# A transformer block with routed experts on one core: scores gathered ahead of the values, attention outputs of both halves in a row, two experts' inputs paired

### What is the reference?

```python
h = patches @ W.T + b
h = h + ssm(layernorm(h))                       # state size 8: scan over the 16 tokens of an image
x = layernorm(h)                                # what follows is added to h: h + ffn(x)
qkv = layer_norm(x, ln1) @ qkv_w + qkv_b
scores = einsum('bhqd,bhkd->bhqk', q, k) / math.sqrt(D)
attn = softmax(where(causal, scores, NEG_INF))
y = einsum('bhqk,bhkd->bhqd', attn, v);  x = x + y @ proj_w + proj_b
# mixture of experts, 8 experts, top 2, capacity 160
logits = layer_norm(x, ln2) @ w_g               # rank in the expert by a cumulative count
xb = einsum('nec,nd->ecd', sec_mask, xf)
h = gelu(einsum('ecd,edf->ecf', xb, fc_w) + fc_b, approximate=False)
out = einsum('ecf,efd->ecd', h, pj_w) + pj_b
y = einsum('nec,ecd->nd', cb_weight, out);  x = x + y
```

### What does the change do?

- Attention: all three groups of scores come first (first heads of half 0, first heads of half 1, last heads), the values' matmuls behind them; on DVE the values are copied behind the three softmaxes. The transposes of both halves come together, then both halves are attended, then both are projected.
- The last layer norm runs its two halves step by step, with no work between them. ACT runs a one-element Exp ahead of the softmax.
- Zero matmuls: fewer around attention, nine new ones ahead of the last norm's transposes.
- State-space layer: C goes to a bank of its own, and the residual matmuls come behind `sz_ready`.
- Experts 0 and 1: the last 64 channels of both are dispatched and multiplied in the two halves of PE at once; `dispatch(2)` moves behind their hidden layer. Gelu takes their halves in turn.
- `TILE` equals `PAIR` (32), so the scores keep their tiles.

```diff
-WARM = dict(patches=8, norm=3, scan=2, ssm_norm=10, router=5, probabilities=2,
-            spreading=6, second_group=3, second_spreading=1, attending=1, slots=9,
-            attention_outputs=5)
-WARM_BETWEEN_GROUPS = (3, 0, 11)
+WARM = dict(patches=8, norm=3, scan=2, ssm_norm=10, router=5, probabilities=1, spreading=2, slots=9,
+            attention_outputs=2, attention_norm=9)
+WARM_BETWEEN_GROUPS = (3, 0, 0)
-H2_BANK = (5, 6, 7, 0)
-PT_BANK = (5, 6, 6, 5)
+H2_BANK = (6, 7, 0, 5)
+PT_BANK = (5, 6, 1, 2)
...
+            nc.scalar.activation(gap[0:1, 0:1], zeros[0:1, 0:1], ACT.Exp)
...
-                for q, (to, side, acc) in enumerate(((2, 0, st_acc), (3, 0, None), (3, 1, c_acc), (4, 0, xrep_acc))):
+                for q, (to, acc) in enumerate(((2, st_acc), (3, b_acc), (5, c_acc), (4, xrep_acc))):
...
             scores_first(0)
             last_queries_and_keys()
-            values(0)
-            values(1)
-            pe.wait_ge(qx_act, 2 * U)
+            pe.wait_ge(qx_act, 2 * HT)
+            pe.wait_ge(kT_dve, 2)
+            scores_first(1)
             causal(2)
             pe.wait_ge(qx_dve, 2)
             pe.wait_ge(kT_act, 1)
             scores_second()
-            pe.wait_ge(kT_dve, 2)
-            scores_first(1)
+            values(0)
+            values(1)
...
-                pe.wait_ge(prob_ready, U + u)
+                pe.wait_ge(prob_ready, U + 1)
...
-                            if (pair, i) == (HEADS // 4, 0):
-                                keep_warm(bank[(6, 3)[u]], WARM["attending"])
...
             keep_warm(bank[3], WARM["probabilities"])
             transpose_probabilities(0)
+            transpose_probabilities(1)
+            keep_warm(bank[3], WARM["spreading"])
             pe.wait_ge(v_ready, 2)
-            keep_warm(bank[3], WARM["spreading"])
             attend(0)
-            keep_warm(bank[6], WARM["second_group"])
-            transpose_probabilities(1)
+            attend(1)
             project_attention(0)
-            keep_warm(bank[1], WARM["second_spreading"])
-            attend(1)
             keep_warm(bank[3], WARM["attention_outputs"])
             project_attention(1)
+            keep_warm(bank[5], WARM["attention_norm"])
             transpose_normalised(2, 0)
...
+            def dispatch_pair():
+                for e in range(2):
+                    pe.wait_ge(oh_ready, NT * (e + 1))
+                    for t in range(NT):
+                        ins = mm(bank[INTO[e]][:, 0:CAP], xs[:, t, 0:P], oh[:, e, t, :], start=(t == 0), stop=(t == NT - 1))
+                ins.then_inc(xb_acc, 1)
+                for t in range(NT):
+                    for e in range(2):
+                        ins = mm(bank[INTO[0]][e * LAST:(e + 1) * LAST, CAP:2 * CAP], xs[:, t, P:D], oh[:, e, t, :],
+                                 start=(t == 0), stop=(t == NT - 1), skip_group_check=True, tile_position=(0, e * LAST))
+                ins.then_inc(xb_acc, 1)
...
-            dispatch(0)
-            dispatch(1)
-            pe.wait_ge(xbT_ready, 2)
+            dispatch_pair()
+            hidden_pair()
             dispatch(2)
-            hidden(0)
-            hidden(1)
             project(0)
...
             shift(0)
             last_queries()
             normalise(0)
+            shift(1)
+            shift(2)
+            normalise(1)
+            normalise(2)
             copy_values(0)
             copy_values(1)
-            shift(2)
-            normalise(2)
-            shift(1)
-            normalise(1)
-            outputs_of_odd_heads(0)
...
+            for u in range(U):
+                outputs_of_odd_heads(u)
...
-            layer_norm(2, x1, add_attention, affine=(QP_L2W, QP_L2B), between=lambda: outputs_of_odd_heads(1))
+            layer_norm(2, x1, add_attention, affine=(QP_L2W, QP_L2B))
```

More of the change, by code:

```diff
@@ L33 @@
 PAIRS = HALF // PAIR
-FIRST, SECOND = P // PAIR, LAST // PAIR
+HT = 2
+TILE = HT * DH
+FIRST, SECOND = P // TILE, LAST // PAIR
 U = 2
@@ L73 @@
 C_OWNER = C_DUMP + J
-C_W = C_OWNER + E + E // QUAD
+C_QM = C_OWNER + E + E // QUAD
+C_W = C_QM + HT
 R_TWIN, R_TOKEN, R_FIRST, R_SHARE = D, D + LAST, D + LAST + 1, D + LAST + 2
@@ L94 @@
 LATE = min(BLOCK_OF[SENT:])
-WARM = dict(patches=8, norm=3, scan=2, ssm_norm=10, router=5, probabilities=2,
-            spreading=6, second_group=3, second_spreading=1, attending=1, slots=9,
-            attention_outputs=5)
-WARM_BETWEEN_GROUPS = (3, 0, 11)
+HALVES = [(e, m) for m in range(2) for e in range(2)] + [(e, m) for e in range(2, E) for m in range(2)]
+WARM = dict(patches=8, norm=3, scan=2, ssm_norm=10, router=5, probabilities=1, spreading=2, slots=9,
+            attention_outputs=2, attention_norm=9)
+WARM_BETWEEN_GROUPS = (3, 0, 0)
 QK_BANK = ((3, 4), (5, 6))
 S_BANK = (1, 2, 5)
-GROUPS = (0, 2, 1)
 T_BANK = (((4, 5), (2, 3)), ((1, 2), (7, 0)), ((1, 2), (5, 6)))
-H2_BANK = (5, 6, 7, 0)
-PT_BANK = (5, 6, 6, 5)
+H2_BANK = (6, 7, 0, 5)
+PT_BANK = (5, 6, 1, 2)
 O_BANK = ((7, 0, 3, 4), (1, 2, 5, 6))
@@ L121, in owners, with hidden_count, inputs_count @@
     return np.stack([np.full(P, e) for e in range(E)] + [e + p // REST for e in range(0, E, QUAD)], axis=1)
+def hidden_count(e, f):
+    return HALVES.index((e, f // (KF // 2))) * (KF // 2) + f % (KF // 2) + 1
+def inputs_count(e):
+    return 2 * max(e, 1) + 1
 def empty_slots():
@@ L148, in constants @@
     c[:, C_OWNER:C_OWNER + BLOCKS] = owners()
+    c[:, C_QM:C_QM + HT] = (p[:, None] // DH % HT == np.arange(HT)) * DH ** -0.5
     return c
@@ L209, in vit_block @@
         hs = conv[:, 0, 0, 0:UN]
-        qbm = sb("qbm", [P, 2])
+        qbm = sb("qbm", [P, HT])
         kT_first = sb("kT_first", [P, N])
@@ L216, in vit_block @@
         flat_hid = hid[:, :, :, :].rearrange("p b f s -> p (b f s)")
-        qx_first = flat_hid[:, 0:2 * N].rearrange("p (b a q) -> p b a q", b=B, a=2)
-        qx_second = flat_hid[:, 2 * N:3 * N].rearrange("p (b a q) -> p b a q", b=UB, a=2)
-        px = flat_hid[:, 3 * N:3 * N + NT * HEADS * 2 * T].rearrange("p (t h a q) -> p t h a q", t=NT, h=HEADS, a=2)
+        qx_first = flat_hid[:, 0:HT * N].rearrange("p (b a q) -> p b a q", b=B, a=HT)
+        qx_second = flat_hid[:, HT * N:(HT + 1) * N].rearrange("p (b a q) -> p b a q", b=UB, a=2)
+        px = flat_hid[:, (HT + 1) * N:(HT + 1) * N + NT * HEADS * 2 * T].rearrange(
+            "p (t h a q) -> p t h a q", t=NT, h=HEADS, a=2)
         v = sb("v", [P, NT, D])
@@ L279, in vit_block @@
         hmask = cst[:, C_HM:C_HM + 2]
+        qmask = cst[:, C_QM:C_QM + HT]
         bmask = cst[:, C_BM:C_BM + 2]
@@ L313, in vit_block @@
         dve_step, pool_step = sem("dve_step"), sem("pool_step")
-        choice_added, xrep_acc, c_acc = sem("choice_added"), sem("xrep_acc"), sem("c_acc")
+        choice_added, xrep_acc, b_acc, c_acc = sem("choice_added"), sem("xrep_acc"), sem("b_acc"), sem("c_acc")
+        cz_ready = sem("cz_ready")
         comb_ready, comb_acc, rest_acc, rest_ready = (sem(n) for n in ("comb_ready", "comb_acc", "rest_acc", "rest_ready"))
@@ L497, in _ @@
                 act.wait_ge(qk_acc, 2 * u + 1)
-                for a in range(2):
+                for a in range(HT):
                     nc.scalar.activation(qx_first[:, u * UB:(u + 1) * UB, a, :],
                                          bank[QK_BANK[u][0]][:, 0:UN].rearrange("p (b q) -> p b q", b=UB),
-                                         ACT.Identity, scale=hmask[:, a:a + 1], bias=qbm[:, a:a + 1]).then_inc(qx_act, 1)
+                                         ACT.Identity, scale=qmask[:, a:a + 1], bias=qbm[:, a:a + 1]).then_inc(qx_act, 1)
+            nc.scalar.activation(gap[0:1, 0:1], zeros[0:1, 0:1], ACT.Exp)
             def exponentials(g):
-                act.wait_ge(shifted, GROUPS.index(g) + 1)
+                act.wait_ge(shifted, g + 1)
                 nc.scalar.activation(prob[:, g, :], prob[:, g, :], ACT.Exp).then_inc(exp_ready, 1)
@@ L524, in outputs_of_even_heads @@
                                          scale=bmask[0:HALF, 0:1]).then_inc(o_ready, 1)
-            for g in GROUPS:
+            for g in range(U + 1):
                 exponentials(g)
[L528 to L532, removed]
+            for t in range(NT):
+                if t != NT - 2:
+                    spread_probabilities(t)
+            for u in range(U):
+                outputs_of_even_heads(u)
             nc.scalar.activation(gap[0:1, 0:1], zeros[0:1, 0:1], ACT.Sigmoid)
@@ L549, in _, with gelu @@
                                      scale=(1.0, -1.0)[k]).then_inc(wgt_ready, 1)
[L550 to L561, removed]
+            def gelu(e, m):
+                act.wait_ge(fc_acc, HALVES.index((e, m)) + 1)
+                if e >= HB:
+                    act.wait_ge(pj_acc, QUAD + 1)
+                if e - HB >= QUAD:
+                    act.wait_ge(pj_acc, len(OUTPUTS))
+                for n in range(KF // 2):
+                    f = m * KF // 2 + n
+                    nc.scalar.activation(
```

(83 more changed lines are left out.)

### Where does the old version spend its time?

How to read it: one execution, slowest core, us unless ns; L and a number is a source line. 1 busy time by engine, 2 the same in 40 slices (tenths; PEclk the granted TensorE clock), 3 DMA queues, 4 the chain that set the end, 5 groups by cost and what they waited for, 6 DMA issues and landing times.

```text
span 136.0 us, 3398 instructions
## 1 busy us (share of the span) xinstructions
PE 123.9 (91%) x1437; PEld 92.7 (68%) x1437; DVE 61.9 (46%) x207; ACT 40.4 (30%) x101; POOL 26.0 (19%) x31
## 2 busy tenths in 40 slices
PE   6999599988999965999898799999999999999991
PEld 2788286554555652356464399888998888899880
DVE  2006847927724374317576873401460154261562
ACT  0041115671532611423622400261405501615000
POOL 0001300000895000000220077700007152020000
PEclk9999999999999996589999999999999999999999
DMA  3999899998500000000347999929401011004403
GB/s 99 353 304 351 267 362 400 417 500 349 177 0 7 5 5 0 5 0 5 124 158 246 422 422 353 415 92 168 117 0 57 30 36 58 0 0 123 142 0 116
DMA packets 11841, 22.72 MB, mean 167 GB/s; under 512 B 3090, under 2 KB 7875, under 8 KB 11795
## 3 DMA queue, kind: packets, MB, share of 16 engines
q1 hardware_dynamic: 9376, 19.40, 40.2%
q10 hardware_dynamic: 1730, 1.36, 3.5%
q0 software_dynamic: 720, 1.75, 3.5%
HBM read 19.58 MB, written 4.26 MB: 175 GB/s over the span
## 4 chain that ended last, share of the span: by engine, by line
PE 68%; DVE 17%; DMA 5%; issue 4%; ACTq 2%; ACT 2%; POOL 1%; DVEq 0%
PE bank L917 12%; PE bank L897 10%; PE bank L902 6%; PE bank L572 6%; DMA tokw<-in_tok_w 5%; PE bank L864 5%; DVE conv L1071 4%; PE bank L922 3%; PE bank L928 2%; PE bank L815 2%; PE bank L804 2%; PE bank L626 2%; DVE st L999 2%; PE bank L744 2%; DVE xT L1131 2%
## 5 line engine op out<-in xcount | busy, mean ns | idle before, releaser
L559 ACT ACTIVATE hid<-bank,ppt 128x160 f32<-128x160 f32 x48 | 14.6, 402 | 33.3 <-PE bank L902 33.3
L572 PE MATMUL bank<-zeros 128*128 128x512 bf16 x72 | 22.0, 438 | 1.2 <-DVE zeros L1046 1.2
L917 PE MATMUL bank<-pjw,hid 128*128 128x192 f32 x96 | 17.2, 330 | 0.0
L917 PEld LDWEIGHTS bank<-pjw,hid 128*128 128x128 f32 x96 | 15.4, 190 | 0.7 <-issue 0.7
L393 POOL TENSOR_TENSOR rstd<-ve,cst 128x2 f32<-128x2 f32 x6 | 4.3, 724 | 59.3 <-DVE ve L1012 40.9
L1253 DVE TENSOR_TENSOR conv<-bank,pjb 128x192 f32<-128x192 f32 x10 | 3.6, 358 | 25.1 <-PE bank L917 23.1
L572 PEld LDWEIGHTS bank<-zeros 128*128 128x128 bf16 x72 | 6.9, 106 | 9.2 <-issue 3.1
L428 POOL DMA_INDIRECT choice_out<-conv,put x7 | 6.7, 958 | 26.8 <-DVE put L1233 13.6
L420 POOL DMA_INDIRECT slot_rows<-tokw,to_row x8 | 8.0, 997 | 9.7 <-DVE to_row L1200 7.6
L897 PE MATMUL bank<-ssm,fcw 128*128 128x160 f32 x60 | 9.2, 303 | 0.0
L897 PEld LDWEIGHTS bank<-ssm,fcw 128*128 128x128 f32 x60 | 8.4, 190 | 0.3 <-issue 0.3
(11 more groups left out here) (156 smaller groups left out, 186.6 us busy)
## 6 DMA issues: line engine op xcount, KB each, us to landing
fcw<-in_fc_w SPq DMA_DIRECT2D x8, 768.0 KB, 9.5
pjw<-in_pj_w SPq DMA_DIRECT2D x8, 576.0 KB, 10.3
pat<-in_patches SPq DMA_DIRECT2D x6, 256.0 KB, 4.5
slot_rows<-in_empty SPq DMA_DIRECT2D x1, 1300.0 KB, 15.8
pat<-slot_rows SPq DMA_DIRECT2D x7, 130.0 KB, 2.5
choice_out<-zeros SPq DMA_DIRECT2D x1, 768.0 KB, 17.1
pjb<-in_pj_b SPq DMA_DIRECT2D x1, 768.0 KB, 3.7
pat<-choice_out SPq DMA_DIRECT2D x4, 192.0 KB, 3.2
```

The costliest lines, as they stand in the source:

```text
L559: nc.scalar.activation(hid[:, e % HB, f, :], bank[2 * (e % 2) + m][:, n * CAP:(n + 1) * CAP], ACT.Gelu, bias=ppt[:, PP_FCB + e * KF + f:PP ...
L572: mm(to[:], zeros_b[:, 0:P], zeros_b[:], start=True, stop=True)
L917: ins = mm(to[:, 0:D], hid[:, first_e % HB, f, 0:P], pjw[:, first_e, f, :], start=(f == 0), stop=(f == KF - 1))
```

### How fast was the old version?

| what | value |
|---|---|
| median of 3 runs | 138.07 us (137.9 to 139.03) |
| the profiled execution | 137.8 us, its span 136.0 us |
| PE busy, share of the span | 123.9 us (91%) |
| DVE busy | 61.9 us (46%) |
| ACT busy | 40.4 us (30%) |
| chain that ended last, by engine | PE 68%, DVE 17%, DMA 5%, issue 4% |
| zero matmuls of `keep_warm` (L572) | 72, 22.0 us busy |

### What did the forecast say?

From scores to router, hand-overs between PE, ACT and DVE were taken to bound the kernel, not PE's real work. Terms 1.2 + 6.4 - 0.8 + 1.0 + 0.2 = 8.0 us, less about 1 for the clock, gave 131.0 us, range 127.8 to 134.5.

### Did it help?

Change in run time: -3.1%.

| | before | after |
|---|---|---|
| median of 4 runs, us | 137.99 (137.31 to 139.03) | 133.71 (133.43 to 136.04) |
| ratio, 95% interval | | 0.9689 (0.9618 to 0.9760) |
| the profiled execution, its span, us | 137.8, 136.0 | 136.04, 134.2 |
| zero matmuls, count and PE busy us | 72, 22.0 | 54, 15.8 |

The changed kernel is 4.3 us faster by the medians. The profiled execution of it is one of its slower ones: its first transfers landed 1.27 us later than in the trace of before (8.25 against 6.98 us on the chain), and its clock was low for longer than in the fast ones, a mean of 0.949 over the execution against 0.961 to 0.973 in most of them. So the traces are compared from the first matmul of the queries and keys on, 37.26 us before and 38.13 us after, and a second trace of the same kernel stands beside this one further down.

The account below looks back on a forecast made before the run.

Parts of the forecast that it names:

- attention's output part: First transpose of probabilities to end of second attend: both halves in a row take 5.4 us instead of 11.76, 6.4 less.
- The wrong step: Transposes of probabilities, waiting for all three softmaxes, start near 52.8 us, 1.2 us earlier, if the 2.45 us gap stays.
- The softmax's length: Between last score and transposes: about eight steps like the 0.42 us one, some 3.3 us.
- The clock: PE already at clock 0.50 behind the scores, now with fewer zero matmuls: about 1 us taken off the gain.
- The small terms: Outside attention's main part: pairing gains nearly 1.0 us, state outputs' own bank 0.2 us, four-tile last norm costs 0.8 us.
- Pairing experts 0 and 1: In the experts: removes four of 24 one-hot matmul slots of 0.28 us, a gain of nearly 1.0 us.
- The state-space layer: The state outputs' own bank gains 0.2 us.
- Handling four tiles in the last norm behind attention: The last norm handles four tiles behind attention instead of two, costing an estimated 0.8 us.
- The route to slower: Score gap grows 2.74 us, clock 0.50 through first experts adds some 8: about 140.8 us; slower by over 1%: 0.04.

### Why the prediction held in its range, and where it failed

The forecast was 131.0 us in a range of 127.8 to 134.5; measured were 133.71 us, 4.3 us less than before, where 7.0 us less was forecast. The direction and the largest gain were right. One step had the wrong sign, and the range was wide enough to hold it. Two traces of the changed kernel were taken; where they differ, both numbers are given.

**The main cause of the gain** is attention's output part, from the first transpose of probabilities to the end of the second attend (the matmuls of probabilities with values): 11.76 us before, 6.35 and 4.44 us after. The forecast had 5.4 us for it, so a gain of 6.4 us, and it lies between the gains of the two traces, 5.4 and 7.3 us. Two things make it, and each was run apart.

- The order. With the old interleaved order of this part and of the norm behind it put back in the changed kernel, the time rose by 2.9 us (136.90 us, 1.4 us either way). With the clock held at 1.00 by zero matmuls between the scores, the same swap of orders cost 2.2 us (133.39 against 131.25 us, 1.2 us either way): the output part took 7.5 us in the old order and 4.64 us with both halves in a row, and the norm gave 0.85 us of that back.
- The zeros. With nothing but zero matmuls cut in the kernel before, from 30 to 14, the time fell by 1.9 us by the medians (135.76 us against 137.65) and 2.4 us by the ratio. Its output part took 9.71 us instead of 11.76. The kernel before had 2.67 us of zeros right ahead of the first attend, which began 3.89 us behind the first transpose; with fewer zeros it began 2.22 us behind it. So the zeros meant to fill PE's waits had themselves stood in the way of the first attend.

The two were run in different kernels, so that they add up in the changed one is argued and not shown.

**The wrong step** was the start of the transposes. The forecast took the values' matmuls off the way of the last scores, kept one gap of 2.45 us in the scores, and had the transposes 1.2 us earlier. Counted from the first query matmul they came 2.96 us later in the first trace and 2.26 us later in the second. The softmax's length was right (3.1 us from the last score to the last normalised weight, forecast 3.3). The step's sum does not come out of its rows: the last score before ended at 53.06 us, by this line of the chain that ended last (start us, us, what):

```profile
52.55 0.51 PE bank L744 x16
```

Less the values' 2.74 us and with 3.3 us of softmax behind it, that gives 53.6 us, 0.4 us earlier than 54.02 and not 1.2. And two things were not as assumed:

- Taking 2.74 us of work out from ahead of the scores did not bring their end forward by as much. Put back there in the changed kernel, the values moved the scores' end by only 0.7 us (14.9 us behind the first query matmul instead of 14.1). The pause in the scores grew instead: in a row, the last two score groups stopped twice, for 2.03 and 2.25 us in the first trace and for 1.76 and 1.17 us in the second, where before there were 2.45 and 0.33 us. The pause can be filled for free: 18 zero matmuls of 3.99 us between the score groups left the scores' end at 14.0 us. That PE lacks instructions there is the reading that fits.
- Behind the gaps the clock is at 0.50, and the values now stand between the scores and the transposes. They took 5.05 us instead of 2.74, ended 2 us after the softmax, and with a zero matmul of 0.54 us held the transposes up by 2.5 us in both traces.

Even with the pauses filled and the clock at 1.00, the transposes began 17.1 us behind the first query matmul, against 16.76 us before: the earlier start that the forecast counted on was not there in that trace either.

**The clock** was put at 1 us of loss beyond that of the kernel before. With the zero matmuls between the scores the clock is at 1.00 all through the trace and the kernel takes 131.25 us, 2.3 us less than the change by the ratios, with 1.3 us either way. That is what the half clock costs the changed kernel in all, since the scores themselves end no earlier. The clock was low for 6.8 us in the trace of before, mostly under zeros and transposes, and for 13.7 and 10.2 us in the two of the change; how much of the 2.3 us the kernel before paid too, no run shows.

**The values' place alone** brought nothing. Put back ahead of the last scores, with all else as changed, they gave 133.96 us against 133.76. The transposes began 1.7 and 1.0 us earlier than in the change's two traces, but the clock stayed at 0.50 through them.

**The small terms** come near. Pairing experts 0 and 1 gained 0.94 us (forecast nearly 1.0): from the first one-hot matmul to the first `project` 11.34 us instead of 12.28. That it came so near is partly luck, since four slots of 0.28 us make 1.13 us, the one-hot matmuls gained only 0.74 (6.79 to 6.05 us), and the paired hidden layers, which the forecast left out, gave the other 0.20. The state-space layer gained 0.39 us (forecast 0.2): VectorE's first product began 1.25 us behind the silu instead of 1.68, before the last of the state matmuls had ended. C's own bank and the later residual matmuls were not run apart there. Handling four tiles in the last norm behind attention cost 0.75 and 0.98 us in the two traces (forecast 0.8). The one-element Exp ahead of the softmax was not run apart either.

The route to slower, a gap grown by 2.7 us and half clock through the first experts, came true in part: the gaps grew by 1.5 us in all in the first trace and by 0.15 us in the second, and the clock was back by 64 us, well ahead of the experts.

### What carries over to other kernels?

In this kernel runs of tiny matmuls stopped where no semaphore held them, and long matmuls between such groups, real or zero, took up the pause: 3.99 us of zeros moved the scores' end by -0.1 us and saved 2.3 us behind them, since the clock stayed up. So where a trace shows such a pause, try to put work into it before taking work away from ahead of it. A zero matmul is free only while PE waits; in front of work whose inputs are ready it is time on the chain, so recount the zeros whenever the order around them changes. Where two halves go through the same chain of engines, run each step for both halves before the next, so that one half's copies hide behind the other's matmuls; here that was worth 2.2 us at full clock.

### What did the runs show of the hardware that had not been expected?

PE goes on at a nearly even pace in a stretch of tiny matmuls. In the first trace of the changed kernel it went on at 48.15 and at 51.98 us, 3.83 us apart, and between the two gaps lie 128 matmuls and some 127 weight loads, by the timeline of PE (start, us, engine, line, operation):

```profile
48.15 0.24 PE L769 MATMUL bank<-kT_first,hid 32*32 32x16 f32 x6 [2.03 <-issue]
48.33 0.28 PE L759 MATMUL bank<-cstb 128*128 128x256 bf16 x1
48.54 1.19 PE L780 MATMUL bank<-kT_second,hid 32*32 32x16 f32 x121
51.98 0.30 PE L780 MATMUL bank<-kT_second,hid 32*32 32x16 f32 x7 [2.25 <-issue]
```

In the six traces with two stops in the scores, PE goes on 3.5 to 4.1 us after it did the time before. The page of the first trace lists the queue that moves instructions (queue: packets, MB, share of 16 engines' span):

```profile
q8 instruction: 11, 0.18, 0.5%
```

that is 0.18 MB in 11 packets, 16 KB each. The Trainium skill, page "Runtime: NRT & Kernel Launch", section "Instruction fetch mechanics", says that a sequencer refills its instructions in blocks of 16 KiB, 256 instructions, while it executes, and that the cost is mostly hidden. The spacing of the gaps and the packets' size agree with the block. When the packets move fits too: in the same trace two of them show in stretches of 0.1 us (the last number is GB/s):

```profile
45.70:45.80 0.10, 0.10 (x34) 0.10 (x25) 0.09 (x1) 0.10 (x1) 0.00 (x0) 1.00 0.55 164
49.60:49.70 0.10, 0.10 (x15) 0.03 (x4) 0.00 (x0) 0.10 (x1) 0.00 (x0) 1.00 0.58 164
```

PE goes on 2.4 and 2.3 us after them. The same holds for all 14 stops in the scores of the eight traces, between 2.3 and 2.7 us after such a packet, also where zero matmuls left a stop of only 0.1 us; that the packet brings the instructions that PE waits for is read from this timing and not shown apart. That the cost is hidden does not hold here: in the first trace the two blocks with the last two score groups each ended in a stop, of 2.03 and 2.25 us, and 4 us of zero matmuls between the groups hid nearly all of it.

The clock's part differs from execution to execution: the same kernel was back at 1.00 before its attends in one trace and after them in the other, 25.1 against 27.5 us from the first query matmul to the last norm. Without the gaps it stayed at 1.00 in the traces of both kernels that had the zeros between the scores.
